# Weight rows turned back by DMA transposes in place of TensorE in a fused attention and FP4 feed-forward kernel

## The edit

The rows of the second and third chunk and of w_down are split into a high and a low part in SBUF, while rows still lie on partitions, and each part is turned by a DMA transpose into the operand layout. TensorE waits for all parts of the second chunk, of the third chunk, and of w_down ahead of the first product that reads them. The maxima of hidden tiles 12 to 15 of the first chunk, and the maximum over the first two chunks, are taken during the last four token tiles of the third chunk. The half-precision identity's semaphore is joined with another. The first chunk's weights are turned back as before.

```diff
+        wdh = ba[1][:, 0:FP // 2].bitcast(F16)
+        wdl = ba[1][:, FP // 2:FP].bitcast(F16)
...
+        def w_parts(c):
+            rows = (None, xs[0], qd[1][:, :])[c].bitcast(F16)
+            return rows[:, 0:D], rows[:, D:2 * D]
...
# SyncE
-            for f in range(FT):
+            def w_back(c, j):
+                for s, ready in enumerate((QW.hi, QW.lo)):
+                    sp.wait_ge(ready, j + 1)
+                    sp.dma_start(wqtile(c, j, s), w_parts(c)[s], transpose=True).then_inc(s_wb, 16)
+
+            def store_wd(f):
                 n = P if f < FT - 1 else FL
...
+            for j in range(CJ[1], CJ[2]):
+                w_back(1, j)
+            for i in range(3):
+                for f in range(4 * i, min(4 * i + 4, FT)):
+                    store_wd(f)
+                w_back(2, CJ[2] + i)
             sp.wait_ge(s_w1st, 16)
...
+            for j in range(CJ[2] + 3, NW):
+                w_back(2, j)
+
+            def wd_back(c):
+                for s, (rows, ready) in enumerate(((wdh, QD.hi), (wdl, QD.lo))):
+                    sp.wait_ge(ready, c + 1)
+                    sp.dma_start(wd[:, :, c, s, :], rows, transpose=True).then_inc(QD.T, 16)
+
+            wd_back(0)
             sp.wait_ge(h_mm, 2 * NT)
             sp.dma_start(w1_tail, acc_dram[3]).then_inc(s_aw, 16)
+            for c in range(1, KT):
+                wd_back(c)
             for g in range(2, NG):
...
# GpSimd, pair0
-                pool.wait_ge(QW.T, j)
+                pool.wait_ge(QW.lo, j)
                 dequantised(QW, j, qa[2], small[2], NBX, qd[2])
...
# TensorE
             gate_up(0, 1, 1)
-            turn_back(QW, J0, qd[2], 6)
...
-                if last:
-                    turn_back(QW, j, qd[2], 6)
                 gate_up(0, t + 1, 1)
-                if not last:
-                    turn_back(QW, j, qd[2], 6)
...
-                turn_back(QW, j, qd[0], 6)
-            pe.wait_ge(QW.lo, J1)
+            pe.wait_ge(s_wb, 32 * (J1 - J0))
...
             pe.wait_ge(s_wdg, 16 * FT)
-            pe.wait_ge(QW.lo, NW)
+            pe.wait_ge(QW.a, NW)
+            pe.wait_ge(QW.kept, NW)
             pe.wait_ge(QT.lo, NT)
...
             for c in range(KT):
+                if c:
+                    pe.wait_ge(QD.a, c)
+                    pe.wait_ge(QD.kept, c)
                 for f in range(FT):
-                    if c and f % 4 == 0:
-                        pe.wait_ge(QD.lo, 3 * (c - 1) + f // 4 + 1)
                     m = turn(flat[:, 5 * 512 + f * P:5 * 512 + (f + 1) * P], wd_rows[:, f, c, :])
                 m.then_inc(QD.P, 1)
                 for u in range(WD0 + 4 * c, WD0 + 4 * c + 4):
+                    if u == 2 * NT:
+                        pe.wait_ge(s_wb, 32 * (NW - J0))
                     gate_up(u // NT, u % NT, u % 2)
-                pe.wait_ge(QD.dq, c + 1)
-                pe.wait_ge(QD.kept, c + 1)
-                turn_groups(QD, bq[0], c, 5)
...
-            pe.wait_ge(QD.lo, 3 * KT)
...
                 if isinstance(t, int) and t == 0:
-                    pass
+                    pe.wait_ge(QD.T, 32 * KT)
...
# VectorE
+            def w_low(c, j, src):
+                hi, lo = w_parts(c)
+                v.wait_ge(QW.hi, j + 1)
+                V.scalar_tensor_tensor(out=lo, in0=src, scalar=1.0 / LEVEL, in1=hi, op0=ALU.mult,
+                                       op1=ALU.subtract).then_inc(QW.lo, 1)
...
             wd_max(0)
-            low2(1, CJ[2] - 1, 6)
+            w_low(1, CJ[2] - 1, qd[2])
             h_mult(0, NT - 1, 1)
...
-            def d_lows(c):
-                lows(QD, c, 5, lambda f0, nf: (wd[:, f0:f0 + nf, c, 0, :], wd[:, f0:f0 + nf, c, 1, :]))
+            def d_low(c):
+                v.wait_ge(QD.hi, c + 1)
+                if c:
+                    v.wait_ge(QD.T, 32 * c)
+                V.tensor_tensor(wdl, bq[0], wdh, ALU.subtract).then_inc(QD.lo, 1)
...
                 h_mults(u + 3)
-                if c == 0:
-                    for t in range(NT - 4, NT):
-                        h_max(0, t)
...
-                d_lows(c)
+                d_low(c)
                 h_maxima(u + 3)
-                if c == 0:
-                    v.wait_ge(h_red, 2 * NT)
-                    largest(0, 0, CH[2][0], 0, NT)
             for u in range(WD0 + 4 * KT, 3 * NT):
                 h_mults(u)
                 h_maxima(u)
+                if u < 3 * NT - 2:
+                    h_max(0, 2 * u - 4 * NT - 12)
+                    h_max(0, 2 * u - 4 * NT - 11)
+                if u == 3 * NT - 3:
+                    v.wait_ge(h_red, 3 * NT - 2)
+                    largest(0, 0, CH[2][0], 0, NT)
...
# ScalarE
+            def w_high(c, j, src):
+                act.wait_ge(QW.dq, j + 1)
+                if positive(j - J0):
+                    act.wait_ge(s_wb, 32 * (j - J0))
+                A.activation(w_parts(c)[0], src, ACT.Copy, scale=1.0 / LEVEL).then_inc(QW.hi, 1)
...
                 if c:
-                    act.wait_ge(QD.T, 3 * c)
+                    act.wait_ge(QD.lo, c)
...
-                for u in range(WD0 + 4 * c, WD0 + 4 * c + 4):
+                ahead = 4 if c == 0 else 3
+                for u in range(WD0 + 4 * c, WD0 + 4 * c + ahead):
                     silus(u)
-                for g, (f0, nf) in enumerate(GROUPS):
-                    act.wait_ge(QD.T, 3 * c + g + 1)
-                    A.activation(wd[:, f0:f0 + nf, c, 0, :], four(ps[:, 5 + g, 0:nf * P]), ACT.Copy).then_inc(QD.hi, 1)
+                if c == 0:
+                    act.wait_ge(s_zero, 1)
+                else:
+                    act.wait_ge(QD.T, 32 * c)
+                act.wait_ge(QD.dq, c + 1)
+                A.activation(wdh, bq[0], ACT.Copy).then_inc(QD.hi, 1)
+                if ahead == 3:
+                    silus(WD0 + 4 * c + 3)
```

More of the change, by code:

```diff
@@ L218, in ffn_kernel @@
         n_xs, n_xT, n_hi, n_lo = (sem(f"norm_{s}") for s in ("rows", "turned", "high", "low"))
-        s_ident = sem("half_identity_ready")
+        s_wb = sem("gate_up_levels_landed")
         s_xst = [sem(f"x_turned_stored{g}") for g in range(NG)]
@@ L228, in ffn_kernel @@
         s_mask, s_mb, s_wm = sem("mask_sums_and_flags"), sem("mask_block_sums"), sem("attn_weight_masked")
-        s_at, s_atc = sem("lr_a_turned"), sem("lr_a_copied")
+        s_at, s_atc = sem("lr_a_turned"), sem("lr_a_copied_and_half_identity")
         s_w1f, s_w1s = sem("attn_weight_summed"), sem("attn_scale_ready")
@@ L735, in _ @@
                 if i == 4:
-                    pe.wait_ge(s_ident, 1)
+                    pe.wait_ge(s_atc, 2)
                     pe.wait_ge(s_xg[0], 16 * KT)
@@ L811, in _ @@
             pe.wait_ge(s_wdg, 16 * FT)
-            pe.wait_ge(QW.lo, NW)
+            pe.wait_ge(QW.a, NW)
+            pe.wait_ge(QW.kept, NW)
             pe.wait_ge(QT.lo, NT)
-            def turn_groups(Z, src, t, bank):
-                for g, (f0, nf) in enumerate(GROUPS):
-                    for f in range(f0, f0 + nf):
-                        m = turn(ps[:, bank + g, (f - f0) * P:(f - f0 + 1) * P], src[:, f * P:(f + 1) * P])
-                    m.then_inc(Z.T, 1)
             for c in range(KT):
+                if c:
+                    pe.wait_ge(QD.a, c)
+                    pe.wait_ge(QD.kept, c)
                 for f in range(FT):
-                    if c and f % 4 == 0:
-                        pe.wait_ge(QD.lo, 3 * (c - 1) + f // 4 + 1)
                     m = turn(flat[:, 5 * 512 + f * P:5 * 512 + (f + 1) * P], wd_rows[:, f, c, :])
@@ L1183, in pair0 @@
                 if not first:
-                    low2(1, j - 1, 6)
+                    w_low(1, j - 1, qd[2])
                 if new and not first:
@@ L1246, in pair1 @@
                     if not first:
-                        v.wait_ge(QW.T, j)
-                        low2(2, j - 1, 6)
+                        w_low(2, j - 1, qd[0][:, :])
                     w_tile(j, 0, 7).tail()
@@ L1263, in _ @@
                 pair1(i)
-            low2(2, NW - 1, 6)
+            w_low(2, NW - 1, qd[0][:, :])
             h_mult(1, WD0 - NT - 1, 1)
@@ L1313, in _ @@
                 if c:
-                    v.wait_ge(QD.T, 3 * c)
+                    v.wait_ge(QD.hi, c)
                 d.dequantised()
@@ L1484, in _ @@
             act.wait_ge(s_pool, 8)
-            A.activation(ident16[:, :], ident[:, :], ACT.Copy).then_inc(s_ident, 1)
+            A.activation(ident16[:, :], ident[:, :], ACT.Copy).then_inc(s_atc, 1)
             root(0)
@@ L1596, in w_kept @@
             def w_kept(j, dst):
-                kept(QW, j, dst, 7, LEVEL, QW.T, j)
+                kept(QW, j, dst, 7, LEVEL, QW.lo, j)
+            def w_high(c, j, src):
[3 more added lines that the diff above has]
+                A.activation(w_parts(c)[0], src, ACT.Copy, scale=1.0 / LEVEL).then_inc(QW.hi, 1)
             def pair0(i, first=False, last=False):
@@ L1604, in pair0 @@
                 if not first:
```

(8 more changed lines are left out.)

## What the kernel has to compute

```python
def nvfp4_qdq(x, select_num):
    s = jnp.maximum(jnp.max(jnp.abs(x)) / (448.0 * 6.0), 1e-12)
    xb = (x / s).reshape(x.shape[:-1] + (D // BLOCK, BLOCK))          # blocks of 16
    sb = jnp.clip(jnp.max(jnp.abs(xb), axis=-1, keepdims=True) / 6.0, 1e-12, 448.0)
    a = xb / sb
    q = jnp.sign(a) * FP4_LEVELS[jnp.digitize(jnp.abs(a), FP4_BOUNDS)]
    dq = (q * sb).reshape(x.shape) * s
    return jnp.where(jnp.arange(D) >= D - select_num, x, dq)          # last 128 columns kept
...
xn = _layernorm(x)
attn = xn @ (weight * block_mask).T
xq = nvfp4_qdq(xn[:, up_reorder_index], 128)
wg = nvfp4_qdq(w_gate[:, up_reorder_index], 128)
wu = nvfp4_qdq(w_up[:, up_reorder_index], 128)
h = silu(xq @ wg.T) * (xq @ wu.T)
hq = nvfp4_qdq(h[:, down_reorder_index], 128)
wd = nvfp4_qdq(w_down[:, down_reorder_index], 128)
ffn = hq @ wd.T * mlp_output_scale + xn @ lr_A @ lr_B
out = x + attn + ffn
```

## Where the time went without the edit

| | before |
|---|---|
| time, median of 3 runs | 550.27 us (547.31 to 551.69) |
| the profiled execution, its time | 553.52 us |
| the profiled execution, its span | 551.6 us |
| TensorE busy | 482.3 us (87%) |
| VectorE busy | 399.5 us (72%) |
| ScalarE busy | 211.1 us (38%) |
| GpSimd busy | 142.1 us (26%) |
| mean granted TensorE clock | 0.945 |

### One profiled run, no edit

One profiled execution on the slowest core, in us unless ns is written; L12 is line 12 of the kernel. 1 busy time (PEld: TensorE's weight loads), 2 busy tenths in 40 slices (PEclk: granted clock), 3 DMA queues, 4 the chain that ended last, 5 costly groups with the idle time before them and its releaser, 6 DMA issues.

```text
span 551.6 us, 7436 instructions
## 1 busy us (share of the span) xinstructions
PE 482.3 (87%) x2574; PEld 266.2 (48%) x2574; DVE 399.5 (72%) x672; ACT 211.1 (38%) x365; POOL 142.1 (26%) x145
## 2 busy tenths in 40 slices
PE   4762488979999999999998979999985989999993
PEld 2561355535555554555444456666432434444441
DVE  2897889938888775677776588783786998999400
ACT  2744565734444443333322221322353434444300
POOL 6732600203333330000720000000124434434410
PEclk9986589979999999999999989999998899999997
DMA  8999864761111110122757000002586568977862
GB/s 260 375 406 365 270 211 153 246 227 38 38 39 38 58 57 1 64 90 78 222 105 219 11 10 1 1 1 77 116 128 91 107 108 143 139 130 122 138 115 38
DMA packets 82668, 69.45 MB, mean 126 GB/s; under 512 B 51665, under 2 KB 64977, under 8 KB 82609
## 3 DMA queue, kind: packets, MB, share of 16 engines
q1 hardware_dynamic: 72672, 40.00, 26.7%
q0 software_dynamic: 9968, 29.10, 22.1%
HBM read 35.33 MB, written 26.41 MB: 112 GB/s over the span
## 4 chain that ended last, share of the span: by engine, by line
PE 64%; DVE 12%; DMA 8%; issue 4%; SPq 4%; ACT 4%; POOL 2%; POOLq 0%; DVEq 0%; ACTq 0%
PE ps L589 19%; PE ps L591 18%; PE ps L590 18%; PE ps L580 8%; DMA RX<-RW 4%; SPq L356 2%; POOL RH L464 1%; SPq L422 1%; DMA RH<-in_L_ffn_w_up_dram,dix 1%; DVE amx L1015 1%; PE ps L685 1%; DMA out_dram<-qd 1%; SPq L365 1%; DMA gate_up_turned_dram<-RH 1%; DVE RW L1102 1%
## 5 line engine op out<-in xcount | busy, mean ns | idle before, releaser
L590 PE MATMUL ps<-RW,RX 128*128 128x512 f16 (+1 forms) x432 | 156.4, 362 | 0.0
L589 PE MATMUL ps<-RW,RX 128*128 128x512 f16 (+1 forms) x416 | 150.7, 362 | 2.2 <-DVE RW L1102 2.2
L591 PE MATMUL ps<-RW,RX 128*128 128x512 f16 (+1 forms) x416 | 150.1, 361 | 0.0
L589 PE MATMUL ps<-RD,RX 128*128 128x512 f16 x176 | 68.4, 389 | 12.4 <-DMA RX<-RW 9.8
L1164 DVE SCALAR_TENSOR_TENSOR RH<-ps,sc,RH 128x512 f32 (+2 forms) x48 | 32.6, 680 | 51.7 <-ACT RH L1594 51.7
L591 PE MATMUL ps<-RD,RX 128*128 128x512 f16 x176 | 68.5, 389 | 0.0
L590 PE MATMUL ps<-RD,RX 128*128 128x512 f16 x176 | 68.4, 389 | 0.0
L580 PE MATMUL ps<-ident,RH 128*128 128x128 f32 x272 | 45.9, 318 | 24.7 <-ACT RH L1518 16.1
L1594 ACT ACTIVATE RH<-ps,sc 128x512 f32<-128x512 f32 (+2 forms) x48 | 30.7, 640 | 89.4 <-PE ps L591 89.4
L590 PEld LDWEIGHTS ps<-RW,RX 128*128 128x128 f16 (+1 forms) x432 | 42.7, 99 | 39.4 <-issue 0.8
L591 PEld LDWEIGHTS ps<-RW,RX 128*128 128x128 f16 (+1 forms) x416 | 41.0, 99 | 41.4 <-issue 1.3
(11 more groups left out here) (161 smaller groups left out, 741.3 us busy)
## 6 DMA issues: line engine op xcount, KB each, us to landing
RH<-in_L_attn_data_dram SPq DMA_DIRECT2D x8, 512.0 KB, 10.0
x_turned_dram<-RX SPq DMA_DIRECT2D x16, 256.0 KB, 5.2
gate_up_turned_dram<-RH SPq DMA_DIRECT2D x3, 1024.0 KB, 11.6
out_dram<-qd POOLq DMA_DIRECT2D x12, 256.0 KB, 4.8
RD<-in_L_ffn_w_down_dram SPq DMA_DIRECT2D x1, 2752.0 KB, 10.8
w_down_turned_dram<-RH SPq DMA_DIRECT2D x10, 256.0 KB, 2.1
out_dram<-RH SPq DMA_DIRECT2D x8, 256.0 KB, 3.2
out_dram<-in_L_attn_data_dram POOLq DMA_DIRECT2D x2, 1024.0 KB, 10.5
```

What stands on the lines that cost most here:

```text
L589: nc.tensor.matmul(dst, lh, rh, start=first, stop=False)
L590: nc.tensor.matmul(dst, lh, rl, start=False, stop=False)
L591: return nc.tensor.matmul(dst, ll, rh, start=False, stop=last)
```

## A guess before measuring

TensorE was taken to set the pace from the first gate/up products to the third chunk's end; about 20 us removed less 5 added gave about 15 us, so 535 us, range 527 to 543.

## On the chip

The kernel now needs 1.4% less time.

The changed kernel takes 543.84 us (median of 16 runs, 539.54 to 550.12) against 551.27 us for the kernel before (16 runs, 546.59 to 553.37): a ratio of 0.986, 95% interval 0.983 to 0.989. That is faster, by about 7.4 us, half of the 15 us that were forecast. The ratio leaves out the two longest runs of the changed kernel (549.62 and 550.12 us), which were in a slower state than the others.

A forecast was written before the change was run, and what follows sets the result against it.

The forecast's parts named there:

- TensorE sets the pace up to the end of the third chunk: From the first gate/up products, TensorE, busy 39.34 of 40 us between 340 and 380 us, bounds time; about 20 us removed.
- the 1.1 us wait for GpSimd: TensorE's wait for GpSimd's product ahead of a turn back, 1.1 us, goes with the turns back.
- About 2 us of new wait at the start of the second chunk: The last tile's high part, low part and two transposes must fit into one product group; about 2 us lost.
- The gate/up part: Second and third chunk: 14 turns back save 6.2 us, waits 1.5 and 1.1 us, less 2 us new wait.
- A transpose lands in 5.5 us, well inside a round, so it is hidden: Two DMA transposes added per weight row block; 5.5 us from issue to landing in the later stage, most hidden.
- a way to the other side: Transposes queue behind gathers and each other; both chunk starts and x's reload wait over 20 us; about 558 us.
- w_down's part: Four turns back save about 6.4 us, waits for w_down's low parts 4.7 us, less 3 us for VectorE.
- less 3 for VectorE: Third chunk: VectorE works through w_down's tile ahead of the multiplications; TensorE waits about 1 us a round, 3 in all.

The follow-up runs named there:

- the gate/up part alone: The change without its w_down part: w_down turned back by TensorE and block maxima as in the kernel before, second and third chunk by DMA; 552.05 us, 1.003.
- the w_down part alone: Kernel before with w_down split in SBUF and turned by DMA, block maxima moved, gate/up tiles still turned back by TensorE; 542.55 us, 0.988.

## Review

### Why the kernel gained half of the forecast

**Outcome and main cause.** The kernel became faster, 0.986 (0.983 to 0.989), because TensorE lost 100 matmuls of turning back (2574 before, 2474 after) and the waits around them, and about 3 us of it came from the down product, where nothing was forecast. It gained about 7.4 us and not 15 chiefly because the DMA transposes of the last gate/up tiles fell into the same stretch as GpSimd's 4 MB copy of x from DRAM to DRAM. A transpose that lands in 2.4 us when undisturbed took 14.8 us there; the buffer with the tile's rows that it reads is the only one, so ScalarE waited 13.1 us for it before it could write the next tile's rows, and behind that, in program order, stood the silu, VectorE's multiplication of the hidden tile and, for 4.36 us, TensorE. That collision cost 6.9 us at the last of the 48 hidden tiles, counted by the start of VectorE's multiplication of each, as the time since the first: with the copy held until the transposes had landed, the lead there over the kernel before went from 4.35 to 11.27 us and the kernel took 536.67 us (0.974); with a second row buffer and the copy left in place, 11.27 us as well and 535.3 us (0.971). Holding the copy in the kernel before changed nothing (1.000).

**What was forecast, step by step.**

- *TensorE sets the pace up to the end of the third chunk, so work taken from it is time.* Right in direction, with less in the first chunk than counted. Between hidden tiles 0 and 15 lie all eight turns back of the second chunk, 0.44 us each, and the 1.1 us wait for GpSimd, 4.6 us together; that stretch fell by 3.5, from 94.99 to 91.52 us. Without its turn back a pair of token tiles took 12.75 us in place of 13.03, 0.28 us less, as two of the groups of transposes left in it took 0.58 and 0.49 us in place of 0.44 each; what made them longer is not shown. In the third chunk the step holds only in part, as the item on w_down tells.
- *About 2 us of new wait at the start of the second chunk.* It was there and smaller: from tile 15 to 16 the multiplications stand 6.75 us apart in place of 5.61, 1.1 us more, with one wait of TensorE for a transpose, 0.9 us, in it.
- *The gate/up part: 6.2 + 1.5 + 1.1 - 2 = 6.8 us.* With the collision taken away it was a lead of 6.6 us at hidden tile 31, the last of the second chunk, in both kernels that take it away; that the sum comes so near is partly luck, as 1.1 us too much gain in the first chunk meets 0.9 us too much new wait behind it. With the collision, the gate/up part alone was 2.3 us behind at tile 47, the last, and brought nothing (552.05 us, 1.003).
- *A transpose lands in 5.5 us, well inside a round, so it is hidden.* **This is the step that failed.** The 5.5 us came from the down product's stage, and were taken for the stretch in which the third chunk's tiles are turned, without asking what else is on the DMA engines there. The profile before could have told: its slices of 262 to 303 us show DMA at 5 to 7 tenths while w_down is gathered and x is copied. The changed kernel has 10.7 us from one weight tile to the next there (hidden tiles 24 to 26), so 5.5 us fit and 14.8 do not. The prediction named a way to the other side, transposes that queue behind gathers and each other, for over 20 us; beside w_down's gathers they landed in 5.9 us at most. It was the copy that was in the way, and one buffer's reuse that made it count. At TensorE the price is two waits, 4.36 and 1.48 us, and 2.4 us for twelve matmuls at the lower clock (4.96 us in place of 2.58), 8.2 us together. Against the kernel with the copy held it shows as 8.5 us at tile 31, of which 1.6 come back by tile 35 and 6.9 are left at tile 47.
- *w_down's part: 6.4 for four turns back, 4.7 of waits, less 3 for VectorE, 8.1 us.* Alone it brought 4.7 us at tile 47 (542.55 us, 0.988). Two terms were mis-sized. The turn back was priced by a forward turn, 1.61 us in a row that follows a wait; the turns back themselves take 1.36 us each in the timeline of the kernel before, 5.4 us for four. And TensorE's wait for VectorE's multiplication is 5.2 us (2.43, 1.36 and 1.36), not 3: 5.4 + 4.7 - 5.2 = 4.9. The mechanism was the one forecast: VectorE works through w_down's next block ahead of the multiplications.

Up to the last hidden tile the parts add: 6.59 us of the gate/up part without the collision and 4.68 us of the w_down part alone make 11.27, the lead of both kernels without the collision; the changed kernel has 4.35. Of the 14.9 us forecast, 6.9 went to the collision, 3.4 to w_down's terms and 0.2 to the gate/up part.

**Behind the last hidden tile.** The medians moved by 7.4 us, 3 more than those 4.35. The forecast had no term for the down product, so this part of the gain is luck. The profiled executions show it: from tile 47 to the end 162.2 us before and 155.6 after. From the third token tile of the down product to the 15th, the products start 7.12 to 7.13 us apart in the changed kernel and 7.1 to 9.3 us in the kernel before, where the transposes of the hidden rows take longer to land (median 5.5 us, 3.8 after) and TensorE waits for them more. The waits of TensorE from 385 us on, before and after (us in total, times, longest):

```profile
PE ps L589 <- DMA RX<-RW: 9.8, 5, 6.6
```

```profile
PE ps L618 <- DMA RX<-RW: 5.5, 1, 5.5
```

The gate/up part alone, the w_down part alone and the two kernels without the collision all have the even steps of 7.12 to 7.13 us; the kernel before with the copy held has uneven ones, 7.1 to 8.4. The times fit: each of the five kernels with even steps gains about 2 to 6 us more in its median than its lead at tile 47, among them the gate/up part alone, 2.3 us behind there and yet level with the kernel before at the end.

**What stays open.** Why these transposes land sooner: the change may move how they meet the additions to the output on the DMA engines, and no run here separates that. The move of the block maxima was not tried by itself; it cannot be what evens the down product, as the gate/up part alone leaves the maxima where they were. And each profile is of one execution.

### What to carry to other kernels

Before work is moved from an engine to DMA, look at what the DMA engines do in that very stretch and not only at how long such a transfer takes elsewhere; here a large copy on another queue took the landing of a transpose from 2.4 us to 11.7 and more. Where a landing time may vary, the staging buffer must not be single: one more buffer was worth as much as removing the disturbance (6.9 us either way). And when TensorE is relieved, look which engine's order of work frees its PSUM: here that was the next limit, and VectorE's order of work took back 5.2 us in the rounds of w_down.

### What the runs showed of the hardware

A large copy made small transposes land five to nearly seven times as late (2.4 us undisturbed, 11.7 to 16.0 beside it), though they ran on another queue and moved little: the gate/up part adds 15,230 packets for 28 transposes, about 544 each, or 34 on each of the 16 engines if they are spread evenly. The copy's 1,104 packets of 277 to 296 us are then 69 on each engine, and its share, 88.6% of 19 us, makes 0.24 us a packet. The Trainium skill, "DMA: Bandwidth & Descriptors", section "Queues, rings and completion order", says that a DMA engine takes turns between the queues that have work, a whole packet at a time. By that rule, if the packets counted in the profile are the packets it speaks of, each of the 34 may wait for one of the copy, an estimate of 34 x 0.24 = 8 us on top of 2.4, where 9.3 to 13.6 on top were measured (11.7 to 16.0 in all); the order of size agrees, and no run here isolates the turns.

The stop of 4.36 us cost TensorE more than itself: from 297 to 301 us the granted clock was 0.50, the lower of its two levels (1.2 GHz in place of 2.4), and the matmuls came 0.43 us apart in place of 0.22; with the copy held, where TensorE had not stopped, the same stretch shows 1.00.
